# Two chained cross-attentions on one core: slot orders for each engine, context loads on SyncE, and a query weight laid out on chip

## The chip, the core and the metric

The kernel runs on one core of a Trainium2 chip. The core has five engines that run on their own and meet through semaphores: TensorE (PE, matrix products, with a separate weight load PEld), VectorE (DVE), ScalarE (ACT), GpSimd (POOL) and SyncE (SP), which here only starts DMAs. TensorE writes to PSUM, which has eight banks. The metric is the time on the device of one execution, in microseconds (us), median of three runs.

## The reference, cut to what matters

```python
# x: [8, 56, 128]; ctx: [8, 1500, 128]
x = x + tanh(g_xattn[0]) * xattn0(layernorm(x), ctx, ctx)      # 16 heads of depth 8
x = x + tanh(g_ffn[0])   * ffn0(layernorm(x))                  # ternary weights, 512 hidden
x = x + tanh(g_xattn[1]) * xattn1(ctx, layernorm(x))           # 8 heads of depth 64
x = x + tanh(g_ffn[1])   * ffn1(layernorm(x))                  # rounded per token and channel
# xattn0: softmax(q k^T) v with q = query @ Wq + bq, k and v from ctx, then @ Wo + bo
# xattn1: xn = LN(ctx) * gamma_x + beta_x; k, v = xn @ Wkv; k turned by position (cos, sin);
#         keys and values of the 56 normalised latents appended; softmax(q k^T / 8) v @ Wo
```

## The kernel before

Every engine has its own program, written out by hand; order between engines comes only from semaphores. There are three stages. The batches are eight, of 1500 context rows each; a batch's context lies as 125 partitions by 12 chunks by 128.

**First attention** (stage A). A prologue (`START`) computes queries for all batches and keys and values for the first two. `w3q` is the query weight, 128 by 4 groups by 3 copies by 32, since queries and keys are split in a high and a low half and stacked in three blocks of 32 partitions; `b3q` is the bias in the same layout. ScalarE's DMA queue loads both: the weight three times, then the bias three times with one 4-byte element per descriptor. VectorE then runs `k_lo_a` (low halves of the keys, L420), the low halves of the queries (L516), `copy_queries` (L478), `stats_a` for batches 0 and 1 (mean and variance of each context row, L458 to L472) and the maxima of the scores of batch 0 (L426). From there on `batch_a` handles batch n on PE and ScalarE (scores L1061, exponential L1409, values L1077) while `prepare_a` on VectorE takes the maxima of batch n+1 and the statistics of batch n+2. `power_c` on GpSimd (L864) makes the inverse deviations out of the statistics. SP starts the context loads; the two of the second attention (L784) wait until all statistics are made (`st_step` at 32).

**Between the attentions** lie the output projection, the first feed-forward layer and the queries of the second attention. ScalarE normalises the context of batch 0 (`xhat_c`, L1398) between the exponentials of the last batch of the first attention.

**Second attention** (stage C). Two lists, `EARLY` and `LATE`, give the order of slots in the two halves of a batch; PE, ScalarE and VectorE all take their order from the same two lists, each picking its own letters. The slots:
- `X0`..`X2`: PE transposes the normalised context of batch n+1 (L1184); ScalarE copies the high half (L1459), VectorE the low half (`x_lo_c`, L567).
- `Kaj`: keys of head pair a, columns j (L1193, three products), into one of two banks; VectorE multiplies by cos and sin (`rotate_c`, L578, two instructions). SP then swaps halves (`swap_halves`, L777, four DMAs for a pair) and GpSimd adds them (`add_c`, L894). The rotation of pair a waits for the add of pair a-2 in the row of all pairs.
- `S0`..`S3`: scores of batch n, u = 0 to 3 (L1254, L1261); VectorE takes their maxima (`max_c`, L587); `E0`..`E3`: ScalarE's exponentials (L1469). Each S waits for the exponential before it, for it uses the same four banks.
- `Tuq`: PE transposes the probabilities (L1275) into one bank, `misc`; ScalarE copies them out (L1497), and the next T waits for that copy.
- `P0`..`P12`: products of probabilities with the context (L1289). `EARLY` holds those of the second half of batch n-1, `LATE` those of the first half of batch n.
- `R`: PE spreads the softmax weights over partitions (L1299), ScalarE copies them (L1501), VectorE multiplies (`finish_c`, L596), GpSimd merges (`merge_c`, L906).
- `A0`, `A1`: weights of the two halves on ScalarE (L1482, L1485), with GpSimd's `below_c` (L913) ahead and `weigh_c` (L920 to L932) behind them.
- `H0`..`H5`: ScalarE normalises the context of batch n+2 (`xhat_c`, L1398), two chunks each.
GpSimd's own order is written in its `early_c` and `late_c`; besides the above it applies gamma (`gamma_c`, L882) and beta (`beta_c`, L888) to the normalised context, which gives the `xn` that the P slots read. The load of the context of batch n+2 (`load_c`, L1518) is issued on ScalarE's queue at the start of `LATE`.

## Time and profile before

| what | us |
|---|---|
| median of 3 runs (lowest, highest) | 687.1 (686.07, 689.62) |
| the profiled execution, as timed | 690.46 |
| its span in the trace | 688.6 |
| TensorE busy | 568.4 (83%) |
| VectorE busy | 475.1 (69%) |
| GpSimd busy | 367.1 (53%) |
| ScalarE busy | 328.1 (48%) |

The prologue lasts until about 54 us, the first attention until about 288, the middle until about 345, the second attention until about 662, and the tail to the end. TensorE is the busiest engine, at 56.8 of 60 us in the first attention and 52.5 to 53.8 of 60 in the second. A busy share of a whole kernel is a mean over stages with different limits, so the stages are read one by one, and an engine's idle time is read together with what ended it.

### The profile page before, as it was taken

To read this page: it belongs to the slowest core of one execution; us is meant where nothing else is said; L and a number is where in the kernel's file an instruction comes from. 1 tells how busy PE (TensorE), PEld (TensorE's weight loads), DVE (VectorE), ACT (ScalarE), POOL (GpSimd) and SP (SyncE) were. 2 spreads that over 40 slices of the span, in tenths; PEclk is the share of its full clock that TensorE was granted. 3 is DMA by queue.
4 is the path that set the end of the run, shared out by engine and by line. 5 is a ranking of instruction groups with operands and counts; after the bars stand their busy time and mean duration, and the time that the engine had idled before them with its cause. 6 is when DMAs were issued, how large, how long until landed. Compare 5 with 4: busy or idle time off the path is not lost.

```text
span 688.6 us, 11070 instructions
## 1 busy us (share of the span) xinstructions
PE 568.4 (83%) x4189; PEld 346.2 (50%) x4189; DVE 475.1 (69%) x929; ACT 328.1 (48%) x646; POOL 367.1 (53%) x279
## 2 busy tenths in 40 slices
PE   4768999999999997863777898989889897998781
PEld 2326465555646553432344565655556555665551
DVE  2893889888888997866696475767667566763115
ACT  2414565555656556450145547563564646445400
POOL 4016655766565585413356565746767464677200
PEclk9967999999999999767799899999999999999995
DMA  4536413040321230012435153352515344131000
GB/s 123 128 89 85 120 44 93 21 114 23 91 64 50 69 90 1 11 80 46 103 88 138 45 135 91 81 126 63 135 46 135 90 102 122 47 90 46 1 0 13
DMA packets 22228, 52.29 MB, mean 76 GB/s; under 512 B 8150, under 2 KB 11926, under 8 KB 22112
## 3 DMA queue, kind: packets, MB, share of 16 engines
q1 hardware_dynamic: 18804, 46.72, 27.4%
q10 hardware_dynamic: 3372, 4.88, 2.6%
q8 instruction: 33, 0.54, 0.3%
q14 instruction: 19, 0.16, 0.1%
HBM read 16.55 MB, written 0.23 MB: 24 GB/s over the span
## 4 chain that ended last, share of the span: by engine, by line
PE 54%; DVE 15%; ACT 11%; DMA 7%; issue 7%; POOL 3%; ACTq 1%; SPq 0%; POOLq 0%; DVEq 0%
PE banks L1077 7%; PE banks L1193 6%; PE banks L1039 6%; PE banks L1254 6%; PE banks L1289 5%; ACT arena L1469 5%; PE banks L1061 4%; PE banks L1275 4%; DMA ctx_nat<-in_ctx 4%; DVE arena L426 4%; PE banks L1020 3%; PE banks L1023 3%; PE banks L1299 2%; DVE arena L587 2%; ACT ctx_nat L1398 2%
## 5 line engine op out<-in xcount | busy, mean ns | idle before, releaser
L426 DVE TENSOR_REDUCE arena<-banks 112x1 f32<-112x500 f32 x192 | 123.9, 674 | 31.6 <-PE banks L1039 30.7
L578 DVE SCALAR_TENSOR_TENSOR arena<-banks,arena 128x500 f32<-128x500 f32 x192 | 128.8, 731 | 11.4 <-PE banks L1193 7.5
L894 POOL TENSOR_TENSOR arena<-arena 128x1500 f32<-128x1500 f32 x32 | 98.9, 3102 | 41.8 <-DMA arena<-arena 41.6
L849 POOL TENSOR_TENSOR arena<-arena 125x896 f32<-125x896 f32 x48 | 100.2, 2087 | 37.2 <-ACT arena L1409 35.9
L1497 ACT ACTIVATE arena<-banks 125x448 f32<-125x448 f32 (+1 forms) x112 | 57.6, 514 | 102.9 <-PE banks L1275 102.8
L1289 PE MATMUL banks<-arena 125*128 125x224 f32 x384 | 93.6, 357 | 1.4 <-DVE arena L596 1.4
L1409 ACT ACTIVATE arena<-banks 125x896 f32<-125x896 f32 x96 | 87.8, 914 | 14.6 <-PE banks L1061 14.0
L587 DVE TENSOR_REDUCE arena<-banks 120x2 f32<-120x1500 f32 (+1 forms) x32 | 57.0, 1780 | 32.9 <-PE banks L1254 23.0
L1039 PE MATMUL banks<-arena 96*112 96x500 f16 x192 | 73.7, 415 | 5.6 <-DVE arena L426 5.3
L1275 PE MATMUL banks<-ident,arena 120*125 120x120 f32 (+1 forms) x416 | 66.6, 279 | 13.1 <-ACT arena L1497 11.8
L1275 PEld LDWEIGHTS banks<-ident,arena 120*125 120x125 f32 (+1 forms) x416 | 56.7, 183 | 33.3 <-ACT arena L1497 22.2
L1289 PEld LDWEIGHTS banks<-arena 125*128 125x128 f32 x384 | 65.8, 192 | 4.9 <-ACT tmp L1501 2.1
L1193 PE MATMUL banks<-arena,wk_hi 128*128 128x500 f16 x192 | 59.7, 394 | 7.7 <-DVE arena L567 5.9
L1254 PE MATMUL banks<-arena 64*56 64x375 f32 (+2 forms) x512 | 51.8, 522 | 16.2 <-ACT arena L1469 8.0
L838 POOL TENSOR_TENSOR arena<-ident_h,arena 112x448 f16<-112x448 f16 x32 | 29.9, 934 | 62.8 <-DVE arena L439 62.8
L1469 ACT ACTIVATE arena<-banks,arena 120x750 f32<-120x750 f32 (+1 forms) x64 | 57.4, 907 | 12.0 <-DVE arena L587 12.0
L1077 PE MATMUL banks<-arena 125*32 125x224 f32 x768 | 57.8, 371 | 1.1 <-ACT arena L1409 0.8
L920 POOL TENSOR_TENSOR arena<-arena 120x4 f32<-120x4 f32 x16 | 3.3, 204 | 98.5 <-ACT arena L1485 98.5
L1061 PE MATMUL banks<-arena 128*125 128x224 f16 x384 | 55.3, 268 | 0.4 <-ACT arena L1385 0.4
L1061 PEld LDWEIGHTS banks<-arena 128*125 128x125 f16 x384 | 44.6, 140 | 14.2 <-issue 5.9
L1039 PEld LDWEIGHTS banks<-arena 96*112 96x112 f16 x192 | 24.6, 132 | 45.6 <-DVE arena L426 27.0
L1398 ACT ACTIVATE ctx_nat<-ctx_nat,arena 125x128 f32<-125x128 f32 x96 | 41.3, 486 | 3.9 <-DMA ctx_nat<-in_ctx 3.7
(181 smaller groups left out, 837.9 us busy)
## 6 DMA issues: line engine op xcount, KB each, us to landing
arena<-arena SPq DMA_DIRECT2D x128, 187.5 KB, 3.4
arena<-arena SPq DMA_DIRECT2D x96, 93.8 KB, 2.2
ctx_nat<-in_ctx ACTq DMA_DIRECT2D x6, 672.0 KB
ctx_nat<-in_ctx SPq DMA_DIRECT2D x5, 750.0 KB
arena<-in_ctx SPq DMA_DIRECT2D x2, 750.0 KB
ctx_nat<-in_ctx SPq DMA_DIRECT2D x2, 672.0 KB
ctx_nat<-in_ctx SPq DMA_DIRECT2D x3, 250.0 KB
arena<-arena SPq DMA_DIRECT2D x2, 375.0 KB, 9.9
```

Source lines behind the costliest of these rows:

```text
L426: dve.tensor_reduce(max3[0:112, k // 3, k % 3:k % 3 + 1], bank[0:112, 0:NB], AX.X, ALU.max)\
L578: ins = dve.scalar_tensor_tensor(out=to, in0=bank, scalar=kb[:, a:a + 1], in1=table_j[:, cols_j], op0=ALU.add, op1=ALU.mult)
L849: pool.tensor_tensor(psum[0:KP], pt[0][0:KP] if k == 1 else psum[0:KP], pt[c % RING_P][0:KP], ALU.add).then_inc(pooled, 1)
L894: pool.tensor_tensor(kr[b.s][:, a, 0:S], kr[b.s][:, a, 0:S], us[a % 2], ALU.add)\
L1039: pe.matmul(banks_of[k % len(banks_of)][0:112, 0:NB], qb[b.s][0:96, g, m * 112:(m + 1) * 112], ks[b.s][0:96, g, j * NB:(j + 1) * NB], star ...
L1061: mm = pe.matmul(st_bank[c % 2][0:KP, g // 2, (g % 2) * GQ:(g % 2 + 1) * GQ], ks[b.s][:, g, c * KP:(c + 1) * KP], qb[b.s][:, g, :], start= ...
L1077: mm = pe.matmul(acc[32 * g:32 * g + 32, min(w, 1) * GQ:(min(w, 1) + 1) * GQ], ones[0:KP, 0:32] if w else val[b.s][0:KP, c, 32 * g:32 * g ...
L1193: mm = pe.matmul(bank[:, 0:NB], w[:, cols_a], v[:, j * NB:(j + 1) * NB], start=(n == 0), stop=(n == 2))
L1254: mm = pe.matmul(score4[64 * c:64 * c + Q, 2 * r + k, 0:keys], q1[rows, a, b.n * Q:(b.n + 1) * Q], kr[b.s][rows, a, start:start + keys], s ...
L1275: mm = pe.transpose(misc[0:n, k * ROWS:(k + 1) * ROWS], prob[u % 2][0:ROWS, r, at:at + n], ident[0:ROWS, 0:ROWS])
L1289: mm = pe.matmul(acc[:, half * QUAD:(half + 1) * QUAD], xn[b.s][0:KP, c, :] if c < NC else lat_nat[0:Q, b.n, :], prob_t[0:KP, h, c, :] if ...
L1469: ins = act.activation(prob[u % 2][0:ROWS, r, 0:2 * w].rearrange("p (k w) -> p k w", k=2), score4[0:ROWS, 2 * r:2 * r + 2, 0:w], ACT.Exp, ...
```

## The change

Prologue: the query weight comes in one DMA in its own layout, the bias as one row. GpSimd lays both out in three copies (`w3q`, `b3r`), four small products with a one on PE put the bias on partitions (in `acc`), and VectorE copies it to `b3q`. ScalarE runs one small activation ahead of everything. `stats_a` of batch 0 moves ahead of the key work on VectorE, that of batch n+1 to the end of the preparation of batch n+1's maxima (before: batch n+2), and GpSimd's `power_c` with it. Loads of w0o, bv and the feed-forward bias move behind the key stacking of batch 1 on SP.

Second attention: the slots of `EARLY` and `LATE` are put in another order, ScalarE and VectorE get lists of their own, GpSimd's order is rewritten, and `load_c` moves from ScalarE's queue to SP's, ahead of the swaps of the batch before. `gamma_c` gets a wait for the P slots that read the same buffer, and `weigh_c` one for the copy of the R before.

```diff
-EARLY = ["X0", "S1", "X1", "T00", "X2", "P0", "K00", "T01", "P1", "E1", "K01", "T02", "P2", "K02", "P3",
-         "K10", "P4", "P5", "S2", "K11", "T10", "P6", "K12", "T11", "P7", "P8", "A0", "T12", "P9", "P10", "E2",
-         "T13", "P11", "P12", "R"]
...
+EARLY = ["X0", "X1", "S1", "T00", "P0", "X2", "P1", "T01", "P2", "P3", "K00", "P4", "K01", "T02", "P5", "P6",
+         "K02", "T10", "P7", "K10", "T11", "S2", "T12", "P8", "P9", "P10", "T13", "K11", "K12", "P11", "R",
+         "P12"]
+LATE = ["S3", "T20", "P0", "K20", "T21", "K21", "P1", "P2", "T22", "P3", "K22", "P4", "K30", "T30", "P5",
+        "P6", "P7", "T31", "S0", "T32", "P8", "K31", "T33", "P9", "P10", "K32", "P11", "R", "P12"]
+
+ACT_EARLY = ["X0", "X1", "T00", "X2", "T01", "E1", "T02", "T10", "A0", "T11", "T12", "T13", "E2", "R"]
+ACT_LATE = ["H0", "H1", "T20", "H2", "T21", "E3", "T22", "A1", "T30", "H3", "T31", "H4", "T32", "H5", "T33",
+            "E0", "R"]
+DVE_EARLY = ["F0", "X0", "X1", "S1", "X2", "K00", "K01", "K02", "K10", "S2", "K11", "K12", "F1"]
+DVE_LATE = ["S3", "K20", "K21", "K22", "K30", "S0", "K31", "K32"]
...
                 if not last:
 
                     copy_queries(at.next(2))
-                    stats_a(at.next(2))
+                if at.first:
+                    dve.wait_ge(w_in, 6 * SEG)
+                stats_a(at.next())
...
+            stats_a(batch_a_of(0))
+            dve.wait_ge(pe_part, part["b3"])
+            dve.tensor_copy(b3q[0:96], acc[0:96, 0:G0]).then_inc(b3_done, 1)
...
             copy_queries(batch_a_of(0))
-            stats_a(batch_a_of(0))
-            dve.wait_ge(w_in, 7 * SEG)
-            stats_a(batch_a_of(1))
...
+            def load_c(b):
+                sp.wait_ge(gam_done, b.n - 1)
+                for p in (slice(0, 112), slice(112, KP)):
+                    sp.dma_start(ctx_nat[b.s][p], ctx_dram[b.n][p]).then_inc(ctx_c[b.s], SEG)
+
             for n in range(1, B):
+                if n + 1 < B:
+                    load_c(batch_c_of(n + 1))
                 for a in range(NP1):
                     swap_halves(batch_c_of(n), a)
...
+            pool.wait_ge(wq_in, 2 * SEG)
+            pool.tensor_copy(b3r[0:1], b3r_in[0:1].rearrange("a (g d) -> a g d", g=G0).unsqueeze(2)
+                             .broadcast_to([1, G0, 3, 32])).then_inc(w3q_set, 1)
+            pool.wait_ge(w3q_set, 1)
+            pool.tensor_copy(w3q, w0[:, 0, :].rearrange("p (g d) -> p g d", g=G0).unsqueeze(2)
+                             .broadcast_to([128, G0, 3, 32])).then_inc(w3q_set, 1)
+            pool.wait_ge(w3q_set, 2)
...
             def gamma_c(b):
                 pool.wait_ge(xhat_done, b.n + 1)
+                if b.n >= 2:
+                    pool.wait_ge(pvc_done, 2 * (b.n - 1))
...
+                if not b.first:
+
+                    p = Batch(b.i - 1 + b.s, 1 - b.s)
+                    pool.wait_ge(t_free, turn_at(b, EARLY, "R") + 1 if g else turn_at(p, LATE, "R") + 1)
...
             def early_c(b):
+                o = Batch(b.i - 1 + b.s, 1 - b.s)
+                beta_c(b)
                 add_c(b, 2)
+                if not b.first:
+                    merge_c(o, 0)
                 add_c(b, 3)
-                if not b.first:
-                    merge_c(Batch(b.i - 1 + b.s, 1 - b.s), 0)
                 below_c(b, 0)
-                beta_c(b)
                 weigh_c(b, 0)
 
             def late_c(b, left=True):
-                n = b.next()
+                n, o = b.next(), Batch(b.i - 1 + b.s, 1 - b.s)
+                if left:
+                    gamma_c(n)
                 if left:
                     add_c(n, 0)
-                if not b.first:
-                    merge_c(Batch(b.i - 1 + b.s, 1 - b.s), 1)
+                below_c(b, 1)
                 if left:
                     add_c(n, 1)
-                below_c(b, 1)
-                if left:
-                    gamma_c(n)
+                if not b.first:
+                    merge_c(o, 1)
                 weigh_c(b, 1)
...
+                if use == 3:
+                    pe.wait_ge(w3q_set, 1)
+                    for g in range(G0):
+                        mm = pe.matmul(acc[0:96, g:g + 1], b3r[0:1, g].rearrange("p r d -> p (r d)"), ones[0:1, 0:1],
+                                       start=True, stop=True, skip_group_check=True)
+                    mm.then_inc(pe_part, 1)
...
-            for r in range(3):
-                act.dma_start(w3q[:, :, r, :], w0q.rearrange("i (g d) -> i g d", g=G0)).then_inc(wq_in, SEG)
-            for r in range(3):
-                act.dma_start(b3q[32 * r:32 * r + 32], b0q.rearrange("(g p) -> p g", g=G0),
-                              allow_slow_non_contiguous=True).then_inc(wq_in, SEG)
+            act.dma_start(b3r_in[0:1], b0q.rearrange("(a d) -> a d", a=1)).then_inc(wq_in, SEG)
+            act.dma_start(w0[:, 0, :], w0q).then_inc(wq_in, SEG)
+            act.wait_ge(const_set, 3)
+            act.activation(tg[:, 0:1], ones[:, 0:1], ACT.Copy)
...
-                if left == 2 and not h:
-                    load_c(b.next(2))
-                for what in slots:
+                for what in ACT_EARLY if h else ACT_LATE:
```

Three places where the order of instructions changes. Line numbers of the changed kernel are its own.

GpSimd in the second half of a batch, before. The rows are the last step of `weigh_c` of half 0, then `add_c` 0, `merge_c`, `add_c` 1 and `below_c`; gamma (L882) follows.

```order
L932 TENSOR_TENSOR nrm_t<-arena 120x448 [waits weight_step]
L894 TENSOR_TENSOR arena<-arena 128x1500 [waits us_in0]
L906 TENSOR_TENSOR arena<-arena 128x2x2x56 [waits pxa_done]
L894 TENSOR_TENSOR arena<-arena 128x1500 [waits us_in1]
L913 TENSOR_TENSOR arena<-arena 120x2 [waits away_done,smax_done]
```

The same place after: `weigh_c`, gamma (L903), `add_c` 0 (L915), `below_c`, `add_c` 1, `merge_c` (L927).

```order
L957 TENSOR_TENSOR nrm_t<-arena 120x448 [waits t_free,weight_step]
L903 TENSOR_TENSOR arena<-ctx_nat,rows 125x1536 [waits pvc_done,xhat_done]
L915 TENSOR_TENSOR arena<-arena 128x1500 [waits us_in0]
L934 TENSOR_TENSOR arena<-arena 120x2 [waits away_done,smax_done]
L915 TENSOR_TENSOR arena<-arena 128x1500 [waits us_in1]
L927 TENSOR_TENSOR arena<-arena 128x2x2x56 [waits pxa_done]
```

Gamma stood behind both adds and stands ahead of both, with a wait on `pvc_done`, which the last P slot raises.

TensorE at the start of the second half, before: R, then S3 (L1254, L1261), K20 (L1193), T20 (L1275), P0 and P1 (L1289).

```order
L1299 MATMUL banks<-arena,ones 128x448
L1254 MATMUL banks<-arena 56x403 x4
L1254 MATMUL banks<-arena 56x347 x4
L1261 MATMUL banks<-arena 56x56 x4
L1193 MATMUL banks<-arena,wk_hi 128x500 x2
L1193 MATMUL banks<-arena,wk_lo 128x500
L1275 MATMUL banks<-ident,arena 125x120 x4
L1289 MATMUL banks<-arena 128x224 x2
```

After: R (L1333), P12 (L1323), S3 (L1288, L1295), T20 (L1309), P0, K20 (L1226).

```order
L1333 MATMUL banks<-arena,ones 128x448
L1323 MATMUL banks<-arena,raw 128x224
L1288 MATMUL banks<-arena 56x403 x4
L1288 MATMUL banks<-arena 56x347 x4
L1295 MATMUL banks<-arena 56x56 x4
L1309 MATMUL banks<-ident,arena 125x120 x4
L1323 MATMUL banks<-arena 128x224
L1226 MATMUL banks<-arena,wk_hi 128x500 x2
L1226 MATMUL banks<-arena,wk_lo 128x500
```

The last P slot moved behind R, and K20 behind T20 and P0.

VectorE in the prologue, before: low halves of keys and queries, the copy of the queries, then two rounds of statistics (L458 to L472, of which the start of the first is shown); the maxima (L426) follow the second.

```order
L415 COPY nrm_t<-banks 128x448
L420 SCALAR_TENSOR_TENSOR arena<-banks,cols,arena 128x500 x3
L516 SCALAR_TENSOR_TENSOR arena<-banks,arena 32x448 x4
L478 TENSOR_SCALAR arena<-arena,table 96x4x56 x4
L458 BN_STATS stats<-ctx_nat 125x6 x12
```

After, from the end of the one round of statistics on: the bias copy (L523), keys, queries, and the maxima (L434) right behind them.

```order
L480 SCALAR_TENSOR_TENSOR arena<-arena 125x12
L523 COPY arena<-banks 96x4
L428 SCALAR_TENSOR_TENSOR arena<-banks,cols,arena 128x500 x3
L530 SCALAR_TENSOR_TENSOR arena<-banks,arena 32x448 x4
L486 TENSOR_SCALAR arena<-arena,table 96x4x56 x4
L434 TENSOR_REDUCE arena<-banks 112x1 x4
```

One round moved ahead of the keys and the other out of the prologue.

## Rows read from the trace of the kernel before

**Rows 1.** The page, its first line: the span.

```profile
span 688.6 us, 11070 instructions
```

**Rows 2.** TensorE by stretch, second attention: length, busy, clock, DMA share, GB/s.

```profile
427.10:465.30 38.20, 33.95 (x236) 1.00 0.41 101
465.30:505.60 40.30, 35.57 (x236) 0.96 0.39 97
505.60:544.20 38.60, 33.94 (x236) 1.00 0.41 101
```

**Rows 3.** TensorE in order of time: start, length, form [idle before <- releaser].

```profile
447.15 1.49 PE L1254 MATMUL banks<-arena 64*56 64x403 f32 x16
...
448.67 0.59 PE L1193 MATMUL banks<-arena,wk_hi 128*128 128x500 f16 x2
...
449.32 0.59 PE L1275 MATMUL banks<-ident,arena 120*125 120x120 f32 x4
449.75 0.93 PE L1289 MATMUL banks<-arena 125*128 125x224 f32 x4
450.52 0.58 PE L1193 MATMUL banks<-arena,wk_hi 128*128 128x500 f16 x2
...
455.79 1.49 PE L1254 MATMUL banks<-arena 64*56 64x375 f32 x16 [0.77 <-ACT arena L1469]
...
463.85 0.39 PE L1275 MATMUL banks<-ident,arena 120*56 120x120 f32 x2 [1.47 <-ACT arena L1497]
...
465.37 1.37 PE L1299 MATMUL banks<-nrm_t,ones 120*128 120x448 f32 x2 [0.56 <-ACT arena L1497]
...
472.55 0.60 PE L1193 MATMUL banks<-arena,wk_hi 128*128 128x500 f16 x2 [0.80 <-DVE arena L567]
...
486.10 0.99 PE L1299 MATMUL banks<-arena,ones 120*128 120x448 f32 x2 [0.70 <-ACT arena L1497]
```

**Rows 4.** The chain that ended last, in the prologue: start, length, what.

```profile
25.33 2.33 DVE stats L458 x12
...
31.95 2.44 DVE arena L426 x4
```

**Rows 5.** The chain again, in the second attention.

```profile
409.04 5.23 DMA ctx_nat<-in_ctx
```

**Rows 6.** GpSimd in order of time: two adds and gamma.

```profile
445.89 2.84 POOL L894 TENSOR_TENSOR arena<-arena 128x1500 f32<-128x1500 f32 x1
...
452.42 3.44 POOL L882 TENSOR_TENSOR arena<-ctx_nat,rows 125x1536 f32<-125x1536 f32 x1
...
485.75 3.36 POOL L894 TENSOR_TENSOR arena<-arena 128x1500 f32<-128x1500 f32 x1
```

**Rows 7.** VectorE in order of time: three rotations, two instructions each.

```profile
450.56 3.96 DVE L578 SCALAR_TENSOR_TENSOR arena<-banks,arena 128x500 f32<-128x500 f32 x6
```

**Rows 8.** Line L777, the swap DMAs: time from issue to landing.

```profile
DMA to landing us min/median/max: 2.5/3.4/7.4
```

**Rows 9.** TensorE in order of time, batch 0 of the second attention.

```profile
365.43 1.49 PE L1254 MATMUL banks<-arena 64*56 64x403 f32 x16 [1.44 <-ACT arena L1469]
...
375.69 1.49 PE L1254 MATMUL banks<-arena 64*56 64x375 f32 x16 [2.41 <-POOL arena L894]
```

**Rows 10.** Stretch behind that wait: length, PE, PEld, DVE, ACT, POOL, clock, DMA.

```profile
377.10:380.60 3.50, 3.50 (x16) 2.62 (x13) 3.01 (x3) 1.19 (x3) 2.08 (x1) 0.51 0.02 5
```

**Rows 11.** TensorE in order of time, prologue.

```profile
11.75 1.10 PE L1017 MATMUL banks<-ident,ctx_nat 125*128 125x125 f32 x4 [1.22 <-DMA ctx_nat<-in_ctx]
...
19.82 3.25 PE L1136 MATMUL banks<-nrm_t,arena 128*96 128x448 f32 x8 [0.94 <-DMA arena<-in_L_xattn_bq]
...
28.76 1.01 PE L1039 MATMUL banks<-arena 96*112 96x500 f16 x4
```

**Rows 12.** SP's and ScalarE's instructions in order of time, last batch of the first attention.

```profile
240.19 2.75 SPq L784 DMA_DIRECT2D ctx_nat<-in_ctx  x4
...
277.06 0.92 ACT L1409 ACTIVATE arena<-banks 125x896 f32<-125x896 f32 x1 [4.18 <-PE banks L1061]
```

83 lines of the change are left out of this document (38 added, 45 removed).

## Prediction

> **What bounds the kernel now.** I read the page's span [rows 1], then busy time by stage, TensorE's instructions in order with the idle time before each, and from each wait over to the engine that ends it. The second attention matters most: TensorE works 33.95 of a batch's 38.20 us [rows 2], and the other engines have slack there. Of the three turns listed two take 38.2 and 38.6 us at a granted clock of 1.00 (the 2.4 GHz level) and one takes 40.3 at a mean of 0.96 [rows 2]. About half of the turns are of each kind, so the mean is 39.4. A turn holds 4.25 us of idle and, in half of the turns, 2 us of low clock. The idle is five waits of one kind [rows 3]: 0.77 before L1254 (S0, for the exponential E3), 1.47 before the last transposes (T33, whose predecessor's copy stands in ScalarE's queue behind E0), 0.56 before L1299 (R), 0.80 before L1193 (K00, for x_lo), 0.70 before L1299 of the other half (R, for T13's copy behind E2). They sum to 4.30. In the prologue the query product waits for the load of bq [rows 11], and 6.6 us of statistics stand in the chain before the first maxima [rows 4].
>
> **Second attention, six full turns** (second half of batch n, first half of n+1, for n = 1 to 6). Work per engine is the same; only the order changes. I walk each half with slot lengths from [rows 3], starts to starts: S 1.52, K 0.65, T 0.43, two P 0.77. The five waits go, each for its own reason. T13 and T33 are now copied ahead of E2 and E0, and K and P slots stand between their transposes and R: the 0.70, 1.47 and 0.56 go. E3 stands early and S0 behind seven P slots: the 0.77 goes. P2 and P3 cover x_lo ahead of K00: the 0.80 goes. The load of the context for batch n+2 was issued by ScalarE at the start of the second half, and it was 5.23 us under way before ScalarE could go on with its normalising steps [rows 5]; SP now issues it half a batch earlier, and H0 and H1 find it landed 17 us before.
>
> A new wait comes in. GpSimd now does gamma first in the second half, and gamma waits (pvc_done) for P12 of the previous batch, the last slot of the first half. Behind it in GpSimd's queue stands add0, on which VectorE's rotation of K20 waits, and on that K22 on TensorE (a ring of two banks), with everything behind K22. TensorE reaches K22 after S3, T20, P0, K20, T21, K21, P1, P2, T22, P3: 1.52 + 3 x 0.43 + 2 x 0.65 + 4 x 0.385 = 5.65 us. The other chain is gamma 3.44 + add 2.84 [rows 6] + two rotations of about 0.7 [rows 7] = 7.7, with handovers 7.9. So K22 waits 2.25 us, and K30 0.35 more behind K21's rotation. The walk finds no other wait: S0 comes at 11.9, ahead of which add1 ends at 9.5; add3 ends 8.1 us into the first half (K32's rotation, four DMA issues, 3.4 us to landing [rows 8], add), and S2 stands at 10.7.
>
> New turn at full clock: 33.95 + 2.6 of idle, less 0.5 (my estimate: each of the five waits also holds up a weight load, by 0.1) = 36.05. Clock: a single idle of 2.41 us [rows 9] was followed by 3.5 us at a mean of 0.51, the 1.2 GHz level [rows 10], which cost 1.7 us. 2.25 is near that, so I take a drop in two turns of three, 1.1 us a turn: 37.15. Saving (39.4 - 37.15) x 6 = **14 us**; bounds 6 (a low stretch in each turn and one more wait of 0.7) and 25 (no low clock, K22 waiting 1.5 only).
>
> **Batch 0 of the second attention** is longer than a turn would be: S3 waits 1.44 for E2 behind late copies, S0 waits 2.41 for add1, whose halves shared the DMA engines with the late context load [rows 9], then come the 1.7 of low clock, and the T33 and R waits (2.0). The new order needs none: gamma of batch 1 needs no P slots, so add0 ends before K22 is reached. Sum 7.5; I take **7**, bounds 4 and 8.5. The last batch keeps its work; the R wait goes in its halves, 0.7 twice: **1.5**, bounds 0 and 3.
>
> **Prologue.** The bq loads held the query product for 0.94 us only, up to 19.82 [rows 11]; K0 to K2 ran until then. What sets K0 is the third transpose, and it waits 1.22 for its context chunk [rows 11], while ScalarE's queue reads Wq three times in 128-byte runs. One contiguous load of Wq takes less of the engines: I take 1.5 us earlier for K0, bounds 0 and 2, and with the 0.9 2.4 in all. The layout on GpSimd (two copies) and the four bias products lie under the wait for the third chunk; uncovered they cost about 1.5. The statistics: stats(0) moves under VectorE's wait, stats(1) to the end of the next batch's preparation, where VectorE has slack. The maxima could then start 6.6 us earlier, but TensorE's first score product comes only at 28.76 [rows 11], 2.8 us before VectorE starts at 31.95 after 0.4 of run-up. Sum 2.8 + 2.4 less handovers = **4.8**, bounds 2.7 and 5.5. VectorE is then busy to the end of the maxima as before, so nothing gives it back.
>
> There is a rule against copies on GpSimd here. GpSimd's add takes 2.84 us in one row and 3.36 in another, beside VectorE's work [rows 6]. The Trainium skill, SBUF — State Buffer, section "Who interferes with whom", says that VectorE and GpSimd share a port pair as an exclusive lock. By that rule the normalisation in the prologue could be held for a whole copy, about 1 us, and the sum would be 3.8 there instead of 4.8.
>
> **Between the attentions.** stats(7) now ends after the last maxima, about 265.6 us on the old axis, and SP's two context loads wait for it; they were issued at 240.2 [rows 12]. ScalarE's first normalising step, interleaved with the exponentials of the last batch, then waits until about 270, some 4 us longer than before. But in that batch ScalarE and TensorE stand still for 4.18 us anyway, for VectorE's weight chain [rows 12], so 4 us of delay fit in: **+0.5**, bounds 0 and +4 (no cover). The Trainium skill, DMA: Bandwidth & Descriptors, "Issuing engines are not separate DMA queues", says that the issuing engine saves only sequencer time. By it the move to SP as such is worth nothing, and only the earlier place counts, which is what the sum assumes.
>
> **Sum**: -4.8 + 0.5 - 7 - 14 - 1.5 = -26.8. The profiled execution took 690.46 (span 688.6 [rows 1]), so 663.7; it stood 3.4 above the median of 687.1, so I forecast **660 us**.
>
> **Rivals.** (a) *The new wait is short and the clock stays up*: GpSimd starts gamma at once and add0 meets the rotation sooner. Then 25 + 7.5 + 5 + 2 = 40 go: 647. For it: gamma and add ran here at 3.44 and 2.84. Against it: P12 is the last slot. Chance 0.17. (b) *The wait brings low clock in every turn, and the cover between the attentions fails*: 6 + 5 + 4.8 + 1 - 3 = 14 go: 673. For it: [rows 10]. Chance 0.15. (c) *The change doesn't do what it says*: the five waits move on to the next copy of the same single bank, whose copies ScalarE makes 14 times a turn, and the second attention stays as it is; the prologue's 4.8 less 3.5 between the attentions remain: 686. Against it: those waits stand behind exponentials, not behind each other. Chance 0.05. (d) *Slower*: the load on SP's queue stands right behind K32's swap, and shares the 16 engines with it. Swaps land in 3.4 us, at most 7.4 [rows 8]. If they took 9, add3 would end at 14.2 us into the first half instead of 8.1, S2 would wait 3.5, and a second low stretch would follow: 36.05 + 2 x 1.6 + 3.5 = 42.7 a turn, +3.3 x 6 = 20 against 14 saved elsewhere: 693. It decides from a landing of about 8.1 us on, above all that the trace shows. Chance 0.05.
>
> **Numbers.** Forecast 0.58, (a) 0.17, (b) 0.15, (c) 0.05, (d) 0.05. The range 647 to 675 takes in (a) and (b) and leaves out (c), (d) and the outer edge of (a). About 0.5% (3.4 us) is what a measurement of this kernel can tell from no change: faster 0.90, same 0.05, slower 0.05.
>
> **What the profile after would show.** In the second attention: L1299 and the last transposes with no idle ahead of them; an idle of about 2.2 us ahead of the third K of the second half with VectorE's rotation as its releaser and GpSimd's add behind that; turns of 36 to 38 us; context loads landing half a batch before use. In the prologue: first maxima at about 27 and no bq in the chain. Between the attentions: the exponentials held by a context load near 266 to 270. Wrong would be: turns above 39 (then S2 or K22 waits longer than worked out), or maxima still from 30 on.

## The result and the profile after

| | before | after |
|---|---|---|
| median, us (lowest, highest; runs) | 686.6 (685.7, 689.6; 4) | 667.4 (667.0, 667.9; 4) |
| the profiled execution, as timed | 690.5 | 667.6 |
| its span | 688.6 | 665.8 |

The ratio is 0.9707 (95% interval 0.9669 to 0.9745): the changed kernel is 2.9% faster. The stages, read from TensorE's instructions in order of time in the two traces:

| stage | before | after | difference | predicted |
|---|---|---|---|---|
| to the first value products | 57.92 | 53.92 | -4.0 | -4.8 |
| from there to the start of the second attention (X0) | 289.72 | 293.04 | +3.3 | +0.5 |
| batch 0, X0 to the R of its second half | 39.27 | 30.99 | -8.3 | -7 |
| six turns, R to R | 236.5 | 223.1 | -13.4 | -14 |
| the rest | 65.2 | 64.75 | -0.5 | -1.5 |

The page after: the span, the clock by slices, the chain, and two groups (busy, mean ns, idle before and what ended it).

```profile
span 665.8 us, 11109 instructions
...
PEclk9958999999999999788689999989899898989986
...
PE 58%; DVE 14%; issue 8%; DMA 7%; POOL 6%; SPq 4%; ACT 2%; POOLq 0%; DVEq 0%
...
L587 DVE SCALAR_TENSOR_TENSOR arena<-banks,arena 128x500 f32<-128x500 f32 x192 | 129.4, 731 | 40.7 <-POOL arena L915 22.4
...
L903 POOL TENSOR_TENSOR arena<-ctx_nat,rows 125x1536 f32<-125x1536 f32 x8 | 27.5, 3440 | 25.7 <-PE banks L1323 25.7
```

The idle times of the last two rows are new, and they are the new wait's two ends: GpSimd waits 25.7 us in all to start gamma (L903) until TensorE's P12 (L1323) is through, and VectorE's rotations (L587) wait 22.4 us for GpSimd's adds (L915).

The six turns of the second attention by stretch: length, busy time of TensorE, its weight load, VectorE, ScalarE and GpSimd, granted clock, DMA share, GB/s. They answer to [rows 2].

```profile
377.95:414.11 36.16, 33.48 (x237) 23.17 (x236) 26.35 (x34) 22.62 (x54) 26.09 (x22) 1.00 0.43 107
414.11:451.19 37.08, 35.02 (x238) 24.16 (x238) 26.44 (x34) 22.64 (x54) 27.16 (x21) 0.95 0.43 105
451.19:488.75 37.56, 35.00 (x238) 24.16 (x237) 26.44 (x34) 22.63 (x54) 24.78 (x21) 0.95 0.42 103
...
sum 223.10, PE 208.87 PEld 144.48 DVE 158.57 ACT 131.29 POOL 154.37; mean PE 34.81 PEld 24.08 DVE 26.43 ACT 21.88 POOL 25.73
```

One turn keeps a mean clock of 1.00, the five others have 0.95, and in those TensorE's busy time is 1.5 to 1.7 us longer for the same work, the turn itself 0.9 to 1.5 us. One turn in order of time (start, length, form, [idle before <- releaser]), TensorE, VectorE and GpSimd:

```profile
431.41 0.92 PE L1333 MATMUL banks<-arena,ones 120*128 120x448 f32 x2
...
433.04 3.45 POOL L903 TENSOR_TENSOR arena<-ctx_nat,rows 125x1536 f32<-125x1536 f32 x1 [4.28 <-PE banks L1323]
436.44 2.85 POOL L915 TENSOR_TENSOR arena<-arena 128x1500 f32<-128x1500 f32 x1
...
439.33 3.97 DVE L587 SCALAR_TENSOR_TENSOR arena<-banks,arena 128x500 f32<-128x500 f32 x6 [3.01 <-POOL arena L915]
...
440.77 0.60 PE L1226 MATMUL banks<-arena,wk_hi 128*128 128x500 f16 x2 [2.06 <-DVE arena L587]
...
442.06 1.01 PE L1226 MATMUL banks<-arena,wk_hi 128*128 128x500 f16 x2
...
445.70 0.59 PE L1309 MATMUL banks<-ident,arena 120*125 120x120 f32 x4
```

This is the chain that the prediction walked: R, P12, gamma, add0, K20's rotation, K22. The wait before K22 is 2.57, 2.06, 2.56, 2.05, 2.57 and 2.04 us in the six turns (predicted: 2.25), and the five waits of [rows 3] are gone. The two lengths of the wait (2.57 and 2.05) go with two lengths of GpSimd's additions: 3.36 us in the turns that wait 2.57, and 2.85 in those that wait 2.05, strictly in turn from batch to batch. VectorE's work is the same in both (26.4 us a turn), so the prediction's reading of [rows 6], that the longer addition is the one beside VectorE's work, doesn't hold; why every other batch takes longer stays open. From 442.06 on the same pair of products takes 1.01 us in place of 0.59: the 1.2 GHz level for some 4 us, after TensorE had sat idle for 2.06.

### The profile page after: what moved, and what is told of

Same layout as the page of the kernel before. It is cut to its first block, busy times and chain, and to the rows that moved or that the text cites. A ratio compares the mean times of both kernels' runs of the same rounds, so it can differ in the third digit from the quotient of the medians.

```text
span 665.8 us, 11109 instructions
## 1 busy us (share of the span) xinstructions
PE 565.8 (85%) x4197; PEld 355.6 (53%) x4197; DVE 471.8 (71%) x930; ACT 331.3 (50%) x647; POOL 368.4 (55%) x281
## 4 chain that ended last, share of the span: by engine, by line
PE 58%; DVE 14%; issue 8%; DMA 7%; POOL 6%; SPq 4%; ACT 2%; POOLq 0%; DVEq 0%
PE banks L1323 10%; PE banks L1226 7%; DMA ctx_nat<-in_ctx 6%; PE banks L1065 6%; PE banks L1309 6%; PE banks L1103 6%; PE banks L1288 5%; POOL arena L915 4%; PE banks L1049 4%; SPq L722 4%; PE banks L1087 3%; DVE arena L587 3%; DVE arena L434 3%; PE banks L1046 3%; PE banks L1333 2%
## 5 line engine op out<-in xcount | busy, mean ns | idle before, releaser
L587 DVE SCALAR_TENSOR_TENSOR arena<-banks,arena 128x500 f32<-128x500 f32 x192 | 129.4, 731 | 40.7 <-POOL arena L915 22.4
L434 DVE TENSOR_REDUCE arena<-banks 112x1 f32<-112x500 f32 x192 | 123.9, 673 | 37.3 <-PE banks L1065 36.2
L915 POOL TENSOR_TENSOR arena<-arena 128x1500 f32<-128x1500 f32 x32 | 99.5, 3109 | 63.7 <-DMA arena<-arena 63.5
L1323 PE MATMUL banks<-arena 125*128 125x224 f32 x384 | 96.2, 365 | 0.9 <-DVE arena L605 0.9
L1226 PE MATMUL banks<-arena,wk_hi 128*128 128x500 f16 x192 | 60.3, 397 | 17.1 <-DVE arena L587 16.7
L1309 PEld LDWEIGHTS banks<-ident,arena 120*125 120x125 f32 (+1 forms) x416 | 59.2, 188 | 25.0 <-issue 9.5
L1323 PEld LDWEIGHTS banks<-arena 125*128 125x128 f32 x384 | 69.2, 198 | 6.3 <-ACT tmp L1534 1.2
L1309 PE MATMUL banks<-ident,arena 120*125 120x120 f32 (+1 forms) x416 | 69.2, 287 | 3.7 <-ACT arena L1530 3.7
L1288 PE MATMUL banks<-arena 64*56 64x375 f32 (+2 forms) x512 | 48.8, 497 | 6.5 <-issue 4.4
L1087 PEld LDWEIGHTS banks<-arena 128*125 128x125 f16 x384 | 44.3, 139 | 14.2 <-issue 6.6
L903 POOL TENSOR_TENSOR arena<-ctx_nat,rows 125x1536 f32<-125x1536 f32 x8 | 27.5, 3440 | 25.7 <-PE banks L1323 25.7
```

The source lines that it names most:

```text
L434: dve.tensor_reduce(max3[0:112, k // 3, k % 3:k % 3 + 1], bank[0:112, 0:NB], AX.X, ALU.max)\
L587: ins = dve.scalar_tensor_tensor(out=to, in0=bank, scalar=kb[:, a:a + 1], in1=table_j[:, cols_j], op0=ALU.add, op1=ALU.mult)
L915: pool.tensor_tensor(kr[b.s][:, a, 0:S], kr[b.s][:, a, 0:S], us[a % 2], ALU.add)\
L1087: mm = pe.matmul(st_bank[c % 2][0:KP, g // 2, (g % 2) * GQ:(g % 2 + 1) * GQ], ks[b.s][:, g, c * KP:(c + 1) * KP], qb[b.s][:, g, :], start= ...
L1226: mm = pe.matmul(bank[:, 0:NB], w[:, cols_a], v[:, j * NB:(j + 1) * NB], start=(n == 0), stop=(n == 2))
L1288: mm = pe.matmul(score4[64 * c:64 * c + Q, 2 * r + k, 0:keys], q1[rows, a, b.n * Q:(b.n + 1) * Q], kr[b.s][rows, a, start:start + keys], s ...
```

## Experiments

Every run was timed beside the kernel before, whose median moved between the sets (688.5 for e1 to e4, 687.3 for e5 to e8, 690.4 for e9 to e11, 687.2 for e12), so kernels of different sets are compared by ratio. The changed kernel's is 0.9707.

| run | median | ratio to before (95%) |
|---|---|---|
| e1 addition ahead of gamma | 640.3 | 0.9313 (0.9276, 0.9349) |
| e2 split wait between the attentions | 663.1 | 0.9646 (0.9617, 0.9675) |
| e3 context load ahead of key copies | 665.6 | 0.9683 (0.9652, 0.9714) |
| e4 all three | 637.5 | 0.9281 (0.9244, 0.9318) |
| e5 second attention's part alone | 667.7 | 0.9713 (0.9686, 0.9739) |
| e6 the other part alone | 683.9 | 0.9942 (0.9914, 0.9970) |
| e7 statistics as before | 663.9 | 0.9654 (0.9625, 0.9684) |
| e8 context load on ScalarE, early | 663.3 | 0.9677 (0.9627, 0.9727) |
| e9 as e4, first turn's load as it was | 637.3 | 0.9235 (0.9210, 0.9261) |
| e10 addition first, statistics as before | 639.2 | 0.9262 (0.9237, 0.9286) |
| e11 context load on ScalarE, late | 683.3 | 0.9869 (0.9821, 0.9916) |
| e12 query weight by DMA | 665.8 | 0.9666 (0.9632, 0.9700) |

Marks of the profiled executions (start of the instruction named, us), which tell more than the totals:

| mark | before | after | e1 | e2 | e5 | e7 | e9 | e12 |
|---|---|---|---|---|---|---|---|---|
| first value products | 57.9 | 53.9 | 54.0 | 54.1 | 58.0 | 53.9 | 53.9 | 53.8 |
| transposes of the folded weights | 287.4 | 288.0 | 287.6 | 282.4 | 287.5 | 283.8 | 281.7 | 287.0 |
| X0, start of the second attention | 347.6 | 347.0 | 345.8 | 342.5 | 347.6 | 341.6 | 341.5 | 346.4 |
| first R of turn 1 | 386.9 | 378.0 | 377.5 | 372.6 | 377.8 | 371.8 | 371.7 | 376.7 |
| last R of turn 6 | 623.4 | 601.1 | 576.4 | 596.1 | 601.6 | 595.6 | 571.2 | 601.0 |
| span | 688.6 | 665.8 | 639.7 | 660.9 | 666.3 | 660.4 | 636.1 | 665.7 |

From the transposes to X0 the profiled executions of the changed kernel, e1, e3, e8, e11 and e12, which share their code there, take 57.9 to 59.5 us, and those of e4 and e10 57.4 and 60.3. A difference in X0 of 1 to 2 us between two kernels is therefore no sign of the edit by itself.

### The wait before K22 (e1)

```diff
             def late_c(b, left=True):
...
-                if left:
-                    gamma_c(n)
                 if left:
                     add_c(n, 0)
+                if left:
+                    gamma_c(n)
                 below_c(b, 1)
```

> The changed kernel with one edit: in the second half of each batch GpSimd does the first addition of the next batch (2.85 us) before the multiplication by gamma (3.44 us) instead of behind it. In the changed kernel the gamma multiplication stands at the head of the half and waits up to 4.3 us for TensorE's products, the addition queues behind it, VectorE's rotation waits up to 3.5 us for the addition, and TensorE sits idle 2.05 to 2.57 us before the third slice of the third pair (K22), six times; in five of the six turns the granted clock then falls and some 4 us of matmuls run at 1.2 GHz. Theory: that chain is the new bound of the turn. Then the six waits go, the clock stays up, a turn goes from 37.2 us to 33.6 to 34.8 us, and the kernel takes 646 to 653 us. Rival: the wait only moves to the next rotation (K30, whose addition now stands behind gamma): 661 to 664 us, with a wait of 1.5 to 2 us before K30 or K31. Second rival: the clock falls all the same though the wait is gone: 651 to 655 us.

Measured 640.3 us, 27 less than the changed kernel. The same place in its trace, GpSimd and TensorE in order of time:

```profile
428.47 2.84 POOL L915 TENSOR_TENSOR arena<-arena 128x1500 f32<-128x1500 f32 x1 [3.17 <-DMA arena<-arena]
431.27 3.44 POOL L903 TENSOR_TENSOR arena<-ctx_nat,rows 125x1536 f32<-125x1536 f32 x1
...
435.09 0.58 PE L1226 MATMUL banks<-arena,wk_hi 128*128 128x500 f16 x2
```

and by stretch:

```profile
377.00:411.00 34.00, 34.00 (x241) 23.99 (x240) 27.05 (x35) 23.34 (x57) 25.34 (x21) 1.00 0.46 114
411.00:444.00 33.00, 33.00 (x237) 23.33 (x236) 26.30 (x34) 22.36 (x54) 25.63 (x21) 1.00 0.47 118
```

The addition runs while TensorE is still in P12, K22 (435.09) starts without idle time, gamma fits in behind, and TensorE is busy for 33.00 of 33 us. Turns take 33.16 us against 37.18, and the clock stays at 1.00. The theory holds and both rivals fall: no wait moved to K30, and the clock did not fall. The gain is larger than the 14 to 21 us that I had allowed. The first halves are as long as before (17.3 us in both kernels); the second halves shrink from 18.87 us (the turn at full clock), and from 19.78 to 20.39 (the others), to 15.86. So the wait cost its own 2.57 us and 0.4 more even at full clock, and with the low stretch 3.9 to 4.5: 24.1 us over six turns. My lower end had subtracted only the wait itself from the turn at full clock. Of the rest of the gain some 1.5 us lie behind the last turn and are no part of the theory: in the tail e1 has 3.23 us for the products of L1379, which take 4.6 to 4.9 us in the changed kernel and in most other kernels here.

### Between the attentions (e2, e7)

```diff
-            sp.wait_ge(st_step, 4 * B)
             sp.wait_ge(misc_free, len(START) + len(USES) * (B - 3) + USES.index("T2") + 1)
             for b in (first, second):
+                sp.wait_ge(st_step, 4 * (B - 1 + b.n))
...
-                    if b.first:
-                        act.wait_ge(rstd_ctx, 2 * B)
+                    if b.n < 2:
+                        act.wait_ge(rstd_ctx, 2 * B if b.n else 2)
```

> The changed kernel with the wait for the statistics split at the passage between the two attentions: the context of the first batch of the second attention is loaded as soon as the statistics of the last batch but one have been read (its buffer is theirs), only the second batch's load waits for the last statistics, and ScalarE's first normalisation waits for the first batch's scale alone. Theory: the 5.12 us for which ScalarE waits for that load at 264.4 (TensorE idle 5.30 us until 270.85) is the statistics' one batch later giving back what the prologue gained; the lead over the kernel before is 2.05 us ahead of this place and 0.24 us behind it. Then 1.8 to 4 us come back: 663.4 to 665.6 us. Rival: VectorE's chain to the folded weights (raw, L411 to L413, ready at 285.9) or the last sums set the end of this stretch: within 0.5 us of 667.4.

Measured 663.1 us. In the changed kernel this passage reads, all engines in order of time:

```profile
263.66 1.60 SPq L789 DMA_DIRECT2D ctx_nat<-in_ctx  x4
...
269.50 0.49 ACT L1432 ACTIVATE ctx_nat<-ctx_nat,arena 125x128 f32<-125x128 f32 x1 [5.12 <-DMA ctx_nat<-in_ctx]
...
270.85 0.97 PE L1103 MATMUL banks<-arena 125*32 125x224 f32 x8 [5.30 <-ACT arena L1443]
...
276.40 0.38 PE L1144 MATMUL banks<-amax,ones 128*128 128x2 f32 x2
...
277.18 0.16 DVE L559 COPY arena<-banks 128x4 f32<-128x4 f32 x1 [8.29 <-PE banks L1149]
...
278.76 2.20 DVE L413 TENSOR_SCALAR raw<-raw 128x512 f32<-128x512 f32 x1
...
285.45 0.43 DVE L413 TENSOR_SCALAR raw<-raw 128x512 f32<-128x512 f32 x1
...
287.99 1.11 PE L1193 MATMUL banks<-ident,raw 128*128 128x128 f32 x4 [1.38 <-DVE raw L569]
```

and in e2:

```profile
271.33 0.16 DVE L559 COPY arena<-banks 128x4 f32<-128x4 f32 x1 [0.64 <-PE banks L1149]
```

The late load holds ScalarE 5.12 us, and TensorE's products of the last batch behind it. In TensorE's queue behind those products stand the column sums of the folded weights (L1144, L1149), and behind these VectorE has 10.5 us of work (277.18 to 287.65) before the transposes. That is why the 4.18 us of idle [rows 12] were no cover: VectorE waits 8.29 us for the column sums, which it does not in e2 (0.64), and the end of the stretch is set by its chain. From TensorE's last wait for GpSimd in the first attention's full turns to the folded transposes it is 50.95 us before, 53.57 after, 50.67 in e2. The theory holds, with a little more than I expected (0.3 us below the range). In the trace 2.9 us of the 4.5 at X0 are the edit's; the rest lies in turns of the first attention, of which the part on e3 speaks.

TensorE's side shows why the cover failed. In the kernel before, TensorE in the last batch:

```profile
273.25 0.38 PE L1118 MATMUL banks<-amax,ones 128*128 128x2 f32 x2 [1.19 <-DVE amax L542]
...
275.69 0.22 PE L1123 MATMUL banks<-arena,wk_hi 128*128 128x1 f16 x2 [2.06 <-DVE arena L548]
```

Its own idle time there is 1.19 and 2.06 us; the 4.18 of [rows 12] is ScalarE's. In the changed kernel it is 5.30. So of the 2.6 us that this stretch grew, 1.2 are TensorE's own delayed products, and 1.38 its wait for VectorE's chain (287.99).

e7 undoes the cause instead of its effect: the statistics are taken two batches ahead again, and GpSimd's `power_c` with them.

```diff
-                stats_a(at.next())
+                if not last:
+                    stats_a(at.next(2))
...
             copy_queries(batch_a_of(0))
+            stats_a(batch_a_of(1))
             maxima(batch_a_of(0), 0, 4)
```

> The changed kernel with the statistics taken two batches ahead again, as before the change: the second batch's statistics (2.6 us of VectorE) return in front of the first maxima, and in each turn VectorE takes those of the batch after next. The new loads and the on-chip layout of the query weight stay. Theory: the prologue gives back about 2.6 us of its 4.0 us at the first maxima, since VectorE is what they wait for; the last statistics end one batch earlier (235 us in place of 262), so the context load between the attentions is early again and its 1.8 us come back: 667.4 + 2.6 - 1.8, so 667.5 to 669 us. Rival: the first maxima do not depend on the second batch's statistics (they wait for TensorE's scores): 665 to 666 us.

Measured 663.9 us: the rival's side, and even below it. VectorE in the prologue:

```profile
24.73 2.41 DVE L466 BATCH_NORM_STATS2 stats<-ctx_nat 125x6 f32<-125x128 f32 x12
...
28.65 2.44 DVE L434 TENSOR_REDUCE arena<-banks 112x1 f32<-112x500 f32 x4 [0.55 <-PE banks L1068]
```

The second batch's statistics fit in a wait of 3.84 us that the changed kernel has before its first maxima (28.00), and the first value products stay at 53.9. So the move of the second batch's statistics won nothing, and it cost 2.7 us between the attentions (50.84 us from the last wait for GpSimd to the transposes, against 53.57) or, by the ratios, 0.5%. The 5.4 us at X0 (341.6 against 347.0) hold more than that: the other half lies in stretches whose length differs between executions of the same code.

### Late context loads in the first attention (e3)

```diff
             for n in range(B - 2):
+                if n + 3 < B:
+                    sp.wait_ge(st_step, 4 * (n + 1))
+                    load_ctx_a(batch_a_of(n + 3))
                 sp.wait_ge(misc_free, use_at(batch_a_of(n), None, "K2") + 1)
                 stack_keys(batch_a_of(n + 2))
-                if n + 3 < B:
-                    sp.wait_ge(st_step, 4 * (n + 1))
-                    load_ctx_a(batch_a_of(n + 3))
```

> The changed kernel with the context load of the first attention issued ahead of the twelve key copies of the turn on the sync engine's queue instead of behind them. Theory: in the changed kernel the load is issued 8.4 to 9.2 us before the transposes that read it, lands no sooner, and the lead over the kernel before shrinks from 4.0 us at 50 us to 2.05 us at 232 us in steps of 0.56, 0.43 and 0.9 at the first transposes of a turn; issued a whole turn earlier nothing waits for it and 1 to 2 us come back: 665.4 to 666.4 us. Rival: those steps come from elsewhere (ScalarE's copies, the order of the banks), or the load of 750 KB beside the key copies makes the copies late: 667 to 669 us, with the same 0.85 us wait at the transposes or a wait for the keys in its place.

Measured 665.6 us, ratio 0.9683; beside 0.9707 the intervals overlap, so the time decides nothing. What the edit aims at is this row of the changed kernel, whose load had been issued at 203.46:

```profile
212.66 0.65 PE L1043 MATMUL banks<-ident,ctx_nat 125*128 125x125 f32 x4 [0.85 <-DMA ctx_nat<-in_ctx]
```

The changed kernel's five turns there take 30.74, 30.67, 30.18, 30.18 and 31.36 us; in e3 each takes 30.17 or 30.18. But e2 and e8, which issue the load where the changed kernel does, have all five at 30.17 to 30.20 as well, and e1 and e6 have one long turn (31.1, 31.3). The load lands 8.4 to 9.2 us after its issue just when it is wanted, and whether it is late differs between executions. So the 1.9 of the 3.3 us that the changed kernel's profiled execution gives back between 54 and 347 us by its turns there are of that kind, no fixed cost of the change. Whether e3 is worth its 0.24% is open.

### The two parts apart (e5, e6)

e5 is the kernel before with the second attention's edits alone; e6 has the others alone (the diff in the section on the change, cut in two).

> The kernel before with the changes of the second attention alone: the new orders of slots, the context load on the sync engine's queue half a batch earlier, GpSimd's new order with its new waits. Prologue, its loads and the order of the statistics are those of before. Theory: the joined change owes nearly all it gained to this part, and the other part nets 0.7 us (4.0 us won before the first maxima, 3.3 us given back by 347 us). Then this kernel takes 667.5 to 669 us beside the changed kernel's 667.4. Rival: the prologue's 4 us do reach the end: 671 to 672 us. Second rival: the 1.8 us at the passage between the attentions come from the second attention's part: below 667.4 us less than the theory, 665 to 666.5 us.

> The kernel before with the other part alone: the query weight laid out on chip, the loads of the prologue reordered, the statistics of a batch taken one batch later. Second attention as before. Theory: 4.0 us are won by the first maxima and 3.3 us given back by the start of the second attention: 685.5 to 687 us, the same as before within what can be measured. Rival: the lead stays: 682 to 683.5 us, 0.5 to 0.7% faster.

e5 took 667.7 us (0.9713): the theory holds, and the second attention's part alone makes as much as the whole change (2.9%). e6 took 683.9 us (0.9942, interval 0.9914 to 0.9970): between theory and rival in its value and wide. Its profiled execution has X0 at 347.2, 0.4 us ahead of before, so its lead is not the prologue's; 2.9 us of it lie in the six turns (233.6 us against 236.5), whose code it shares with the kernel before. One turn alone is 38.94 us there and 40.66 before. That much the low stretches of the clock differ between executions of the same code. The profiled execution is one of e6's longer ones, though (687.3 beside a median of 683.9), so what the lead of 0.6% in its median is made of stays open, and the two parts (2.9% and 0.6%) come to more than the whole, at the edge of what the intervals allow.

### Queue or place (e8, e11)

Both put the context loads of the second attention back on ScalarE, e8 at the start of the first half, e11 at the start of the second, as before the change:

```diff
             for n in range(1, B):
-                if n + 1 < B:
-                    load_c(batch_c_of(n + 1))
...
                 h = 1 if slots is EARLY else 0
+                if h and b.n + 2 < B:          # e8
+                if left == 2 and not h:        # e11
+                    load_c(b.next(2))
```

> The changed kernel with the context loads of the second attention issued by ScalarE at the start of a batch's first half, so about where the changed kernel has them on the sync engine's queue, half a batch ahead of the place in the kernel before. It tells the place apart from the queue. Theory: what counts is that the load lands before ScalarE's normalisation, not who issues it: within 1 us of the changed kernel, 666.5 to 668.5 us. Rival: the issue (1.4 us per batch in the records) or its wait on GpSimd's gamma holds up ScalarE's copies, on which the products of the turn wait: 6 batches by 1 to 1.5 us, 673 to 676 us.

> The changed kernel with the context loads of the second attention back where they were: issued by ScalarE at the start of a batch's second half, in front of its first normalisation (H0), which in the new order of ScalarE stands ahead of the first slice of the turned weights (T20). Theory: the half batch by which the load was moved is what the new order needs. Here H0 waits for a load issued just before it (5.5 to 7.7 us to landing), T20 to T22 and the products queue behind it, and 4 to 7 us are lost in each of six turns, less what the wait before K22 absorbs (2.05 to 2.57 us): 683 to 705 us. Rival: the load lands before T20 is wanted, or K22's wait absorbs all: 667 to 672 us.

e8 has 0.9677 (interval 0.9627 to 0.9727), no slower than the changed kernel. Its six turns take 224.2 us against 223.1, so no 6 us are lost; its lower total comes from ahead of X0 (343.3) and from the tail, where its code is the same. But the turns aren't the same inside. The first halves take 4.7 us more than the changed kernel's (108.4 against 103.8), the second halves 3.5 less (115.8 against 119.3), since the clock stayed up in more of them. What lengthens the first halves is a wait ahead of S2, ScalarE's queue, GpSimd and TensorE in order of time:

```profile
411.53 0.78 ACTq L1544 DMA_DIRECT2D ctx_nat<-in_ctx  x2
...
420.81 3.36 POOL L908 TENSOR_TENSOR arena<-arena 128x1500 f32<-128x1500 f32 x1 [6.50 <-DMA arena<-arena]
...
424.23 1.49 PE L1281 MATMUL banks<-arena 64*56 64x375 f32 x16 [1.24 <-POOL arena L908]
```

The half starts at 410.57, so e8 issues its load 1.0 us into it and just ahead of the swaps (411.80). The changed kernel issues it 3.7 us into the half (417.80, from 414.11) and behind the swaps (415.34); there GpSimd waits 3.05 us for them at the same place, and no S slot waits. This is the mechanism of the prediction's rival (d), at 0.5 to 1.4 us in four of six turns. So e8 changes the queue and, by 2.7 us, the place too; the extra wait fits the place, but no run has the other queue at the very same place.

e11 has 0.9869, 1.7% above the changed kernel, and the six turns of its profiled execution take 239.7 us. That execution is the longest of its four (687.0 us; the others took 676.7 to 683.8), but the wait stands ahead of T21 in five of the six turns (4.0 to 5.0 us; the sixth has no load):

```profile
402.70 1.65 ACT L1425 ACTIVATE ctx_nat<-ctx_nat,arena 125x128 f32<-125x128 f32 x4 [5.04 <-DMA ctx_nat<-in_ctx]
...
404.82 1.19 PE L1302 MATMUL banks<-ident,arena 120*125 120x120 f32 x4 [4.01 <-ACT arena L1523]
```

It absorbs the wait before K22, which shows only in the sixth (2.05), so 16.6 us are lost in the six turns of this execution and not 24 or more. The median of 683.3 stands at the lower edge of the theory's range, the ratio just below it; the mechanism is the expected one. What counts is the half batch; the queue cost nothing that e8's total shows. That agrees with the Trainium skill, DMA: Bandwidth & Descriptors, "Issuing engines are not separate DMA queues", by which the issuing engine saves only the time on its sequencer, and which the prediction had weighed.

### The layout on chip (e12)

The weight and the bias come by six DMAs on ScalarE's queue as before; everything else is the changed kernel.

```diff
-            act.dma_start(b3r_in[0:1], b0q.rearrange("(a d) -> a d", a=1)).then_inc(wq_in, SEG)
-            act.dma_start(w0[:, 0, :], w0q).then_inc(wq_in, SEG)
+            for r in range(3):
+                act.dma_start(w3q[:, :, r, :], w0q.rearrange("i (g d) -> i g d", g=G0)).then_inc(wq_in, SEG)
```

> The changed kernel with the query weight and its bias brought in as before the change: three loads of 64 KB each for the weight and three for the bias on ScalarE's queue, no copies on GpSimd, no bias products on TensorE. The first batch's statistics stay in VectorE's early gap, the value weight and the table stay on the sync engine's queue. It tells apart which part of the prologue's 4.0 us is the layout on chip. In the kernel before the query product stands at 19.82 us after a wait of 0.94 us for the bias loads, in the changed one at 18.73 us without a wait, though behind 1.4 us of bias products. Theory: the layout is worth that 1.1 us and the statistics the rest: here the query product comes at 19.5 to 20 us with a wait on the bias loads, the first maxima at 29.0 to 29.5 us, the first value products at 54.8 to 55.2 us against 53.9 us, and the time is 667.5 to 669 us. Rival: the bias loads land at 17 to 18 us once the table is no longer ahead of them, so that without the bias products the query product is no later than 18.7 us: first value products at 53.9 us or below, and 665 to 668 us.

Measured 665.8 us, 0.9666. TensorE in its prologue:

```profile
13.61 5.05 PE L1037 MATMUL banks<-arena,w 128*128 128x500 f32 x6 [0.77 <-ACT arena L1388]
18.93 3.25 PE L1150 MATMUL banks<-nrm_t,arena 128*96 128x448 f32 x8 [0.27 <-DMA arena<-in_L_xattn_bq]
```

and in the changed kernel's:

```profile
11.56 1.09 PE L1043 MATMUL banks<-ident,ctx_nat 125*128 125x125 f32 x4 [0.78 <-DMA ctx_nat<-in_ctx]
12.58 1.44 PE L1168 MATMUL banks<-ones,arena 1*96 1x1 f32 x8
13.95 4.94 PE L1049 MATMUL banks<-arena,w 128*128 128x500 f32 x6
18.73 3.17 PE L1163 MATMUL banks<-nrm_t,arena 128*96 128x448 f32 x8
```

The rival holds. The query product comes 0.2 us later, with K0 0.3 us earlier, and the first value products stand at 53.8. The layout on chip is worth nothing that shows: its bias products cost what the bias loads did, once the table no longer goes ahead of these on the queue.

### Together (e4, e9, e10)

> The three edits together: the addition ahead of gamma, the split wait between the attentions, and the context load ahead of the key copies. If the three places are independent, the gains add: the changed kernel's 667.4 us less what each alone takes off, 641 to 650 us if all three theories hold. Rival: the gain at the passage between the attentions and that in the first attention are one and the same (a lead that is lost at the next wait): then the sum falls short by 1 to 2 us.

> All three edits as in e4_all_three, but in the first turn of the first attention the context load stays behind the key copies; it goes ahead of them from the second turn on. In e4 the keys of the first turn came late for once (1.16 us, <-DMA arena<-arena at 83.99), in a stretch where the weights of the later layers still load. Theory: that was the load ahead of them: such a wait is gone, the turns of the first attention all take 30.17 us, 635.5 to 637.5 us. Rival: where a load or a copy lands late varies from one execution to the next whatever the order, and 1 us is chance: 636.5 to 639 us, with a wait of 0.5 to 1.2 us in one of the six turns.

> The addition ahead of gamma (e1) joined with the statistics taken two batches ahead again (e7). e1 took 27 us off the changed kernel, e7 3.5 us. Theory: the two places are independent, and the statistics' return gives back the whole stretch between the attentions: turns of 33.2 us, start of the second attention at 341.5 us as in e7, so 636 to 638 us. Rival: with TensorE now busy end to end in the second attention, the lead is lost again before the end or the clock falls in the tail as in e4 (4.92 us for the products of L1379 in place of 3.23): 638.5 to 640.5 us.

e4 (0.9281) falls short of the sum of its parts: 0.9707 - 0.0394 - 0.0061 - 0.0024 = 0.9228. In its trace the lead at the first R of turn 1 is whole (371.2 against 377.5 in e1). Two things are missing: one turn of the first attention waits for its keys,

```profile
83.99 0.42 PE L1065 MATMUL banks<-arena 96*112 96x500 f16 x1 [1.16 <-DMA arena<-arena]
```

and in the tail the products of L1379 take 4.92 us, near what all kernels here but e1 and e8 have, where e1 has 3.23. e9 puts the first turn's load back behind the keys, and that wait is gone, though another turn of the first attention takes 30.56 us in place of 30.17, so that it was the order and not chance isn't shown: 637.3 us beside a before of 690.4, ratio 0.9235, the fastest version here, 4.9% below the changed kernel (0.9235/0.9707). e10 took 639.2 us, in the range of its rival and above the theory's 636 to 638; X0 is at 343.3 and not at 341.5. But its set's before stood at 690.4, and by the ratios the parts add up: 0.9313 - 0.0053 = 0.9260 against 0.9262 measured, with turns of 33.2 us and the same 50.7 us of e7 between the attentions. The 1.7 us at X0 lie in the stretch behind the transposes that varies between executions. The independence holds for it too. Whether e9 beats e10 and e4 lies within or at the edge of their intervals.

## Why the prediction was right, and where it was wrong

The sign and the size were right, the forecast of 660 us was 7.4 below the 667.4 measured. Of these, 3.9 are terms of the sum (26.8 predicted, 22.9 in the spans) and 3.5 the way from the profiled execution to the median, with the rounding: I subtracted the 3.4 us by which before's profiled execution stood above its median, as if the changed kernel's would too. It stood 0.2 above its own. As e6 shows, such an excess can lie in turns with low clock; why the changed kernel, with five such turns, has none isn't known.

- **Six turns, -14.** Measured -13.4, a turn of 37.18 against 37.15 predicted; (39.4 - 37.15) x 6 is 13.5, so half a microsecond of the sum was rounding. The turn at full clock is 36.16, against 36.05 worked out. The five waits went, each, and the new one came where and with the releaser that was named; e1 shows its chain by removing it. The low clock was set at two turns in three; it was five in six, and in turns where the wait was 2.05 a part of the 1.5 to 1.7 us of slow products was won back by the shorter wait. So the mean price came to 1.0 us a turn against the 1.1 assumed; that two misses met there was luck. Before's turns were 39.41. What the prediction did not see is the price of this wait: 4.0 us a turn, more than all that the change netted there (2.2), for two lines of GpSimd's order.
- **Batch 0, -7.** Measured -8.3, within the bounds: all its waits of over 1 us are gone.
- **The last batch, -1.5.** Measured -0.5; the mis-sized step is "the R wait goes in its halves, 0.7 twice". In the first of the two halves 0.97 us were saved (15.26 to 14.29), in the second 0.67 lost (13.16 to 13.83); in the kernel before only the first of them has the R wait (0.70 at 638.65), so "twice" was misread. There are no K slots for a next batch there, and with the new order T slots of the second wait for ScalarE's copies (0.89 and 0.63 us, at 623.59 and 626.47) where the kernel before had one wait of 1.31; that this is the loss was not tested.
- **Prologue, -4.8.** Measured -4.0. The step that failed is "I take 1.5 us earlier for K0" (the first key products): the third transposes still wait for their chunk and start at 11.56 in place of 11.75, and K0 comes 0.3 us later, behind the bias products, which I had put under the wait for the third chunk. The first score product comes at 27.58 instead of 28.76, the maxima no longer stand behind statistics, and with 1.2 and 2.8 us that is the 4.0. e7 and e12 cut it further: undone alone, neither the layout nor the move of the second batch's statistics changes the 53.9. What is left, the first batch's statistics in VectorE's early gap, the order of the loads and ScalarE's early activation, was not parted.
- **The lock.** GpSimd's two copies took 0.5 us each, at 9.58 and 10.13, when the normalisation (6.70, 1.11 us as before) was over, so this place says nothing on the rule. But it shows in the passage above: the same VectorE instruction (L413) takes 0.43 us or 2.20 us, the latter beside GpSimd's additions (6.58 us for three from 278.55). That agrees with the Trainium skill, SBUF — State Buffer, "Who interferes with whom". It is no part of the 3.3 us given back: the kernel before has such rows as well (2.18 and 2.20 us), and the chain from the column sums to the last fold takes 10.4 us there and 10.8 here.
- **Between the attentions, +0.5.** Measured +3.3, inside the bound of +4. The walk to the late load was right (ScalarE goes on at 269.5; I had about 270). The step that failed is "4 us of delay fit in" the 4.18 us of idle. That idle was ScalarE's; TensorE's own was 1.19 and 2.06 us, and it ran into 5.30. And the stretch ends with VectorE's chain, that starts from TensorE's column sums, and these stand behind the delayed products. 2.6 us of the 3.3 are this, and e2 gets them back; 1.9 are late loads in the first attention, which I did not have at all, and -1.2 lies between the folded weights and X0, no more than what varies there between executions.
- **Rivals.** (d), swaps delayed by the load on their queue, did not come: no S slot waits in the six turns; e8, whose load goes ahead of the swaps, has such waits. (In its working a landing of 9 us in place of 3.4 puts add3 at 13.7, not 14.2.) (a) needed the wait to be short; e1 is the kernel in which its outcome, and more, is real.

## What to carry to other kernels

When the order of a queue is rewritten, look at which instruction with a wait now heads it, and swap it with the next before anything is timed: here an addition behind a waiting multiplication cost 24 of the 37.5 us by which e1's six turns are shorter than before's. An idle stretch of an engine is cover for a delay only if the work that ends the stage does not start from something queued behind the delayed work. Split waits for "all" of something (all statistics, all scales) by what each consumer reads.
